# A mixture-of-experts transformer in float32: the first stages in two halves of the images, and second expert layers with features on the partitions

## What was changed

The first stages are done in two parts, nine images (tiles 0 to 2) and seven (tiles 3 to 5). The images' rows of the second part stand on partitions 64 to 105. The transposes, the copies, the embedding's matmuls, the first normalisation, the first attention and the statistics of the second normalisation are issued per part, in an order that interleaves the two.

In the dense experts, experts 0, 1 and 7 keep the second layer by token. For experts 2 to 6 the gates are multiplied into the hidden numbers (`weigh`), and the second layer takes 64 output features as weights and moves 296 tokens; the two halves of the tokens go to the two halves of the partitions, and all five experts accumulate in three banks. For this the gates are transposed, written to memory and read back to all 128 partitions. After expert 6 the three banks are copied to `turned`, transposed back by token in 18 transposes, and added to `a` around expert 7. Some semaphores are merged, the loops over expert pairs are unrolled, and the counts of the matmuls that only keep TensorE busy change (`keep_clock`).

```diff
 LN_EPS = 1e-5
 FAR = 1e30
+PLAIN, TURNED = 2, 5
 
 RT = 64
...
+        gates = wa[:, 0:TURNED * NTOK].rearrange("p (e n) -> p e n", e=TURNED)
+        gateT = w2_cols[0:TT * NE, 0:TR]
...
+        def image_part(half):
+
+            b0, b1 = IMAGES[half]
+            return slice(64 * half, 64 * half + (b1 - b0) * WP)
+
+        def patch_cols(half):
+            b0, b1 = IMAGES[half]
+            return slice(b0 * WP * WP, b1 * WP * WP)
+
+        def patch_rows(half, part, v):
...
-        def emb_in(m, n):
-            return ps[0:KH, 4 + 2 * m + n, 0:288].rearrange("p (x b y) -> p b y x", x=3, b=B)
+            return xin[image_part(half), n * part:n * part + n, 3 * v:3 * v + 3, :].rearrange("p r v c -> p v r c")
+
+        def emb_out(m, half):
+            b0, b1 = IMAGES[half]
+            return xT[:, m, 0:NTOK].rearrange("p (b s) -> p b s", s=S)[:, b0:b1, 1:S]\
+                .rearrange("p b (y x) -> p b y x", y=WP)
+
+        def emb_in(m, half):
+            b0, b1 = IMAGES[half]
+            return ps[0:KH, 4 + 2 * half + m, 0:(b1 - b0) * WP * WP].rearrange("p (x b y) -> p b y x", x=WP, y=WP)
+
+        def pairs(half):
+
+            lo = half * (TT // 2)
...
@@ -416,10 +443,12 @@
         def _(sp):
             load(sp, cst[:, :], consts[:, 0:NKEEP], "ld_cst")
             xd = w["x"].rearrange("b (v r) x c -> (b v) r (x c)", v=WP)
-            for k in range(4):
-                load(sp, xin[:, 4 * k:4 * k + 4].rearrange("p r v c -> p r (v c)"), xd[:, 4 * k:4 * k + 4], f"ld_x{k}")
-                if k == 0:
-                    load(sp, wproj[:], w["L0_tok_W_proj"].rearrange("(k p) d -> p k d", p=128), "ld_wproj")
+            for half, (b0, b1) in enumerate(IMAGES):
+                for k in range(2):
+                    load(sp, xin[image_part(half), 8 * k:8 * k + 8].rearrange("p r v c -> p r (v c)"),
+                         xd[b0 * WP:b1 * WP, 8 * k:8 * k + 8], f"ld_x{2 * half + k}")
+                    if half == 0 and k == 0:
+                        load(sp, wproj[:], w["L0_tok_W_proj"].rearrange("(k p) d -> p k d", p=128), "ld_wproj")
             for i, n in enumerate(("ln1_g", "ln1_b", "ln2_g", "ln2_b")):
                 for k in range(2):
...
             for e in range(NE - 2):
                 sp.wait_ge(sem("ffn_z"), e * 4 + 4)
                 down_load(sp, e % 2, e + 2)
+                if e == PLAIN - 1:
+                    sp.wait_ge(sem("gateT"), 1)
+                    for tt in range(TT):
+                        load(sp, gate_list[:, tt], gateT[NE * tt:NE * tt + NE], "st_place")
+                    sp.wait_ge(sem("st_place"), 16 + 16 * TT)
+                    for i in range(TURNED):
+                        row = gate_list[PLAIN + i].rearrange("t p -> (t p)")[0:NTOK]
+                        load(sp, gates[:, i], rowb(row, 128), "ld_gate")
                 sp.wait_ge(sem("ffn_y_mm"), e * TT + TT)
...
-        def embed(pe, mm, k):
-            for v in range(2):
-                pe.wait_ge(sem(f"patches_copied{v}"), k + 1)
+        def embed(pe, mm, half, k):
+            i, cols = half * KT + k, patch_cols(half)
+            pe.wait_ge(sem(f"patches_copied{i % 2}"), i // 2 + 1)
             for m in range(2):
-                for n in range(2):
-                    ins = mm(ps[0:KH, 4 + 2 * m + n, 0:288], wproj[:, k, KH * m:KH * m + KH],
-                             patT[:, k, 288 * n:288 * n + 288], k == 0, k == KT - 1)
-                    if k == KT - 1:
-                        ins.then_inc(sem("emb_mm"), 1)
+                ins = mm(ps[0:KH, 4 + 2 * half + m, 0:cols.stop - cols.start], wproj[:, k, KH * m:KH * m + KH],
+                         patT[:, k, cols], k == 0, k == KT - 1)
+                if k == KT - 1:
+                    ins.then_inc(sem("emb_mm"), 1)
 
 
...
+            def patch_transposes(half, k):
+                i, part = half * KT + k, image_part(half)
+                n = part.stop - part.start
+                for v in range(2):
+                    pe.wait_ge(sem(f"patches_rows{v}"), half * XP + (128 * k + 127) // (PDIM // XP) + 1)
+                if i >= 4:
+                    pe.wait_ge(sem(f"patches_copied{i % 2}"), (i - 4) // 2 + 1)
+                for v in range(WP):
+                    ins = pe.transpose(ps[:, i % 4, n * v:n * v + n], patches[part, v, 128 * k:128 * k + 128],
+                                       idn[part, part])
+                ins.then_inc(sem("patches_tp"), 1)
+
+            def embedded_rows(half):
+                pe.wait_ge(sem("emb_cols"), 2 * half + 2)
+                for bank, tiles in pairs(half):
+                    for i, tt in enumerate(range(tiles.start, tiles.stop)):
+                        for c in range(2):
+                            ins = pe.transpose(ps[0:TR, bank, D * i + KH * c:D * i + KH * c + KH],
+                                               xT[:, c, TR * tt:TR * tt + TR], idn[0:KH, 0:KH])
+                ins.then_inc(sem("emb_tp"), 1)
...
+            def first_features(half):
+                tiles = half_tiles(half)
+                for i, tt in enumerate(range(tiles.start, tiles.stop)):
+                    pe.wait_ge(sem("rows"), tt + 1)
+                    for c in range(2):
+                        ins = pe.transpose(ps[0:KH, 2 * half + c, TR * i:TR * i + TR],
+                                           t[:, tt, KH * c:KH * c + KH], idn[0:TR, 0:TR])
+                ins.then_inc(sem("tp"), 1 + half)
+
+            def first_qkv(half):
+                pe.wait_ge(sem("cols"), 1 + 2 * half)
+                W3 = D + 2 * HD
+                for bank, tiles in pairs(half):
+                    for i, tt in enumerate(range(tiles.start, tiles.stop)):
+                        for k in range(2):
+                            ins = mm(ps[0:TR, bank, W3 * i:W3 * i + W3], xT[:, k, TR * tt:TR * tt + TR],
+                                     wqkv0[:, k, :], k == 0, k == 1)
+                ins.then_inc(sem("qkv0_mm"), 1)
...
             for k in range(KT):
-                for v in range(2):
-                    n = 2 * k + v
-                    pe.wait_ge(sem(f"patches_rows{v}"), (128 * k + 127) // (PDIM // XP) + 1)
-                    if n >= 4:
-                        pe.wait_ge(sem(f"patches_copied{v}"), k - 1)
-                    for i in range(3):
-                        ins = pe.transpose(ps[:, n % 4, KH * i:KH * i + KH],
-                                           patches[:, 3 * v + i, 128 * k:128 * k + 128], idn[0:KH, 0:KH])
-                    ins.then_inc(sem("patches_tp"), 1)
-                if k == 0:
+                patch_transposes(0, k)
+                if k == 1:
                     pe.wait_ge(sem("ld_wproj"), 16)
                 if k >= 1:
-                    embed(pe, mm, k - 1)
-            embed(pe, mm, KT - 1)
-
-            pe.wait_ge(sem("emb_cols"), 4)
-            for j in range(TT // 2):
-                for i in range(2):
-                    for c in range(2):
-                        ins = pe.transpose(ps[0:TR, j, D * i + KH * c:D * i + KH * c + KH],
-                                           xT[:, c, TR * (2 * j + i):TR * (2 * j + i) + TR], idn[0:KH, 0:KH])
-                ins.then_inc(sem("emb_tp"), 1)
-
-
-            keep_clock(7, 5)
-            to_features("ln1", t)
+                    embed(pe, mm, 0, k - 1)
+            embed(pe, mm, 0, KT - 1)
+            patch_transposes(1, 0)
+            patch_transposes(1, 1)
+            embed(pe, mm, 1, 0)
+            embedded_rows(0)
+            for k in range(2, KT):
+                patch_transposes(1, k)
+                embed(pe, mm, 1, k - 1)
+            embed(pe, mm, 1, KT - 1)
+            first_features(0)
+            embedded_rows(1)
             pe.wait_ge(sem("ld_att0"), 16 * N_ATT0)
-            W3 = D + 2 * HD
-            for tt in range(TT):
-                pe.wait_ge(sem("cols"), 3 * TURN["ln1"] + tt // 2 + 1)
-                for k in range(2):
-                    ins = mm(ps[0:TR, 3 + tt // 2, W3 * (tt % 2):W3 * (tt % 2) + W3],
-                             xT[:, k, TR * tt:TR * tt + TR], wqkv0[:, k, :], k == 0, k == 1)
-                if tt % 2:
-                    ins.then_inc(sem("qkv0_mm"), 1)
-
-
-            keep_clock(7, 18)
+            first_qkv(0)
+            first_features(1)
+            first_qkv(1)
+
+
+            keep_clock(0, 18)
             to_features("ln2", t)
             pe.wait_ge(sem("ld_small"), 16 * N_SMALL)
...
-            def expert_pair(e2, last):
-                for u in range(2):
-                    e = e2 * 2 + u
-                    if not (last and u):
-                        hidden(1 - u, e2 + u, e * 4 + 4)
-                    pe.wait_ge(sem("ffn_z"), e * 4 + 4)
-                    pe.wait_ge(sem(f"ld_up_{u}"), e2 * 16 + 16)
-                    for tt in range(TT):
-                        if tt >= 2:
-                            pe.wait_ge(sem("ffn_y"), e * TT + tt)
-                        else:
```

(275 more changed lines are left out.)

145 lines of the change are left out of this document (63 added, 82 removed).

## The program it belongs to

```python
h = concat([cls, patches(x) @ W_proj + b_proj]) + pos         # 16x16x3 patches: 768 -> 192

def attn0(x):
    y = layernorm(x, g1, b1)
    q, k, v = y @ Wq + bq, y @ Wk + bk, y @ Wv + bv           # 12 query heads, one key, one value head
    q, k = rope(q), rope(k)                                   # 16 numbers per head
    p = softmax(einsum("bshd,bsgd->bshg", q, k) / 4)          # within a token, over the heads
    x = x + (p @ v)
    return x + top1_experts(layernorm(x, g2, b2))             # 8 experts, 192 -> 768 -> 192
h = h + attn0(ln(h))

def dense_experts(x):                                         # every expert for every token
    gates = top2_normalised(softmax(gelu(x @ w1 + b1) @ w2 + b2))
    z = gelu(einsum("bsh,ehd->bsed", x, down_w) + down_b)     # 8 experts, 192 -> 256
    y = einsum("bsed,edh->bseh", z, up_w)                     # 256 -> 192
    return layernorm(x + einsum("bseh,bse->bsh", y, gates), gamma, beta)
h = h + dense_experts(ln(h))
h = h + attn1(ln(h))                                          # 12 heads over the 37 tokens of an image
h = h + slot_experts(ln(h))                                   # 64 slots, each with its own 192 -> 768 -> 192
```

## Where the time went without the edit

| | us |
|---|---|
| measured, median of three | 438.44 |
| the profiled execution's own time | 439.46 |
| span of its profile | 437.5 |
| TensorE busy in matmuls | 380.4 (87%) |
| VectorE busy | 146.9 (34%) |
| ScalarE busy | 116.1 (27%) |
| GpSimd busy | 88.2 (20%) |

### Profiler output for the unedited kernel

One profiled execution on the slowest core, in us unless ns is written; L12 is line 12 of the kernel. 1 busy time (PEld: TensorE's weight loads), 2 busy tenths in 40 slices (PEclk: granted clock), 3 DMA queues, 4 the chain that ended last, 5 costly groups with the idle time before them and its releaser, 6 DMA issues.

```text
span 437.5 us, 7918 instructions
## 1 busy us (share of the span) xinstructions
PE 380.4 (87%) x3070; PEld 262.4 (60%) x3070; DVE 146.9 (34%) x416; ACT 116.1 (27%) x262; POOL 88.2 (20%) x165
## 2 busy tenths in 40 slices
PE   2989889999999899999889899798989966688955
PEld 2757566766676577787566567456556624344534
DVE  2256860112216444233925765751110110101011
ACT  2214221333410542321024562432220220112010
POOL 2023217000054000000245710432320320212000
PEclk9999959999999999999969999699999999779996
DMA  8259971640011031328993003959999999999981
GB/s 239 56 129 397 317 232 41 136 98 19 18 32 21 2 90 54 100 63 321 427 424 142 0 2 103 406 179 412 424 418 423 419 421 420 423 419 417 416 334 43
DMA packets 30486, 98.90 MB, mean 226 GB/s; under 512 B 8197, under 2 KB 18118, under 8 KB 23805
## 3 DMA queue, kind: packets, MB, share of 16 engines
q1 hardware_dynamic: 28671, 97.44, 59.7%
q0 software_dynamic: 1536, 0.93, 1.0%
q10 hardware_dynamic: 253, 0.17, 0.1%
HBM read 95.88 MB, written 2.63 MB: 225 GB/s over the span
## 4 chain that ended last, share of the span: by engine, by line
PE 45%; DMA 16%; issue 14%; DVE 10%; POOL 6%; SPq 4%; ACT 4%; ACTq 0%; DVEq 0%; POOLq 0%
PE ps L568 41%; DMA fc<-in_L_ffn_fc_weight 14%; SPq L302 4%; POOL xsorted L1705 2%; POOL rs L1659 2%; DMA fc<-in_x 2%; PE ps L582 1%; POOL ht L1710 1%; DMA ht<-ysorted,place 1%; PE ps L1012 1%; ACT fc L1469 1%; PE ps L692 1%; DVE st L1067 1%; DVE shared L1098 1%; DVE mv L1071 1%
## 5 line engine op out<-in xcount | busy, mean ns | idle before, releaser
L568 PE MATMUL ps<-fc 128*111 128x192 f32 (+8 forms) x668 | 105.2, 376 | 2.6 <-ACT fc L1544 1.2
L568 PE MATMUL ps<-fc,shared 128*32 128x192 f32 (+3 forms) x1232 | 76.8, 381 | 19.3 <-DMA fc<-in_L_ffn_fc_weight 17.0
L568 PEld LDWEIGHTS ps<-fc 128*64 128x64 f32 (+5 forms) x668 | 71.7, 156 | 31.4 <-issue 19.7
L568 PEld LDWEIGHTS ps<-fc,shared 128*32 128x32 f32 (+2 forms) x1232 | 40.7, 116 | 51.0 <-issue 27.4
L568 PE MATMUL ps<-cst 128*128 128x384 f32 x96 | 33.7, 504 | 0.0
L1635 ACT ACTIVATE shared<-ps 128x384 f32<-128x384 f32 x16 | 7.0, 488 | 92.5 <-PE ps L568 92.5
L1278 DVE SCALAR_TENSOR_TENSOR a<-ps,shared,a 111x192 f32<-111x192 f32 x48 | 20.1, 418 | 32.1 <-PE ps L568 31.9
L568 PE MATMUL ps<-xT,fc 64*128 64x296 f32 x192 | 26.3, 418 | 1.0 <-ACT fc L1599 1.0
L1426 DVE COPY shared<-ps 128x333 f32<-128x333 f32 x8 | 4.0, 506 | 66.7 <-PE ps L1005 66.7
L1750 POOL TENSOR_TENSOR shared<-shared,cst 111x128 f32<-111x128 f32 x48 | 17.6, 402 | 43.1 <-PE ps L1005 43.1
L1658 POOL TENSOR_SCALAR ve<-mv 111x3 f32<-111x3 f32 x12 | 2.3, 196 | 118.8 <-DVE mv L1071 118.2
(11 more groups left out here) (230 smaller groups left out, 465.5 us busy)
## 6 DMA issues: line engine op xcount, KB each, us to landing
fc<-in_L_ffn_fc_weight SPq DMA_DIRECT2D x33, 1152.0 KB, 25.1
fc<-in_L_ffn_fc_weight SPq DMA_DIRECT2D x21, 1536.0 KB, 21.4
fc<-in_L_attn_W SPq DMA_DIRECT2D x4, 1152.0 KB
fc<-in_L_attn_W SPq DMA_DIRECT2D x4, 768.0 KB
fc<-in_L_ffn_down_w SPq DMA_DIRECT2D x16, 192.0 KB, 3.3
fc<-in_x SPq DMA_DIRECT2D x4, 432.0 KB, 7.2
fc<-in_L_attn_W SPq DMA_DIRECT2D x4, 384.0 KB
fc<-in_L_ffn_up_w SPq DMA_DIRECT2D x8, 192.0 KB, 2.4
```

The source lines that it names most:

```text
L568: return pe.matmul(o, l, r, start=start, stop=stop, **k)
```

## Forecast, written ahead of the run

TensorE was taken to bound the embedding and dense experts, with engine hand-overs limiting 26.5 to 52.2 us. The sum was 438.4 - 2.8 - 3.1 = 432.5 us, range 428.5 to 437.5.

## On the chip

Slower: a run takes 0.79% more time than it did.

The changed kernel takes 441.70 us (median of 20 runs, 438.81 to 445.65), the kernel before 438.35 us in 20 runs taken with them: a ratio of 1.0079, 95% interval 1.0051 to 1.0106. It is 0.8% slower, where 432.5 us was forecast.

What follows compares the result with a forecast made beforehand.

Steps and rivals of the forecast that it cites:

- The first term: First stages, to 52.2 us: halves fill about half of 6.3 us of hand-overs, less some overhead; 2.8 us saved.
- a wait that the prediction had dismissed: Dense experts: the gates' way through memory was said to have several microseconds of slack, so no wait was charged.
- the second term: Dense experts: five turned second layers save 5.2 us, the last expert pays 2.1 us; net 3.1 us saved.
- The step that failed: Patch embedding: same matrix work, start about a microsecond sooner, narrower transposes in 12 steps; not expected to finish earlier.
- a start a microsecond sooner: Patch embedding: in halves it can start about a microsecond sooner, set against 12 steps of six narrower transposes.
- The overlap that was hoped for: 26.5 to 52.2 us: one half's arithmetic fills the other's hand-overs, about half of 6.3 us; 2.8 us after some overhead.
- several microseconds of slack: Dense experts: claimed for VectorE's gating and the gates' way through memory, so neither was charged.
- extra work for the last expert: Last dense expert: six more VectorE additions at 0.42 us and 18 transposes, some hidden; 2.1 us charged.
- the very sum of the prediction: Dense experts: 5 x 1.04 = 5.2 us saved, less 2.1 us for the last expert; net 3.1 us.
- Later stages: Behind the dense experts: claimed to follow TensorE and shift with it, with no gain or loss of their own.
- The rival named in the prediction: Turned layers: pairs don't run side by side, 6.5 us per expert instead of 4.3; about 449 us; slower had chance 0.08.

Runs made afterwards that it cites:

- halves kept at the high level: First stages in halves, dense experts as in the kernel before, plus ten matmuls keeping TensorE busy in idle time: 441.54 us against 439.81, ratio 1.0103.
- the kernel with TensorE kept busy: The changed kernel plus five matmuls that only keep TensorE busy, around the first patch transposes: 437.28 us, kernel before 439.62, ratio 0.9961.

## Afterwards

### Why the prediction was wrong

It forecast 432.5 us as 2.8 us less in the first stages and 3.1 us less in the dense experts. The first term had the wrong sign: in the profile of the changed kernel the tokens' places in the top-1 experts, with which these stages end, are known at 74.1 us instead of 63.4. And a wait that the prediction had dismissed ate the second term in its own stage.

**The main cause is the halves.** With the first stages in halves and the dense experts as before the kernel took 447.0 us where the kernel before took 439.8 (medians; four runs, 441.7 to 451.4). The same step shows in two other pairs of kernels that differ in the first stages alone. With five turned experts the ratio to the kernel before goes from 0.9926 to 1.0079, with four from 0.9860 to 0.9989, that is by 1.5% and 1.3% (by the medians over all executions, 1.1% both times). The step that failed is the one that expected the embedding to end no later than before, because "its matrix work is the same", and at the clock level of before.

**The embedding's own work is the term that was mis-sized.** The prediction saw that narrower transposes come twice as often, set them off against a start a microsecond sooner, and charged TensorE nothing. At the high level one slice of pixels costs the halves 0.50 + 1.27 us and 0.50 + 1.02 us, together 3.29 us; in the kernel before it cost 0.50 + 1.94 = 2.44 us. Six slices make 5.1 us. Six transposes took 0.50 us with 96, with 54 and with 42 columns, so half the columns saved nothing; and four matmul instructions of 324 and four of 252 columns take 2.29 us where eight of 288 took 1.94 for the same columns. That second excess isn't explained here.

**The clock level wasn't asked for.** The prediction priced every matmul of the first stages at the high level. In the changed kernel's profile four matmul instructions of 324 columns took 2.40 us in the first half's embedding, and 1.27 us (start to start of what follows) where TensorE had been kept busy from 3.6 us on; that moved the end of the embedding from 37.3 to 29.7 us and the whole from 1.0079 to 0.9961 of the kernel before. And while the parts change hands, from 37.3 to 44.2 us, TensorE is busy for 4.15 of 6.90 us, the granted clock falls to half, and the second part's query, key and value matmuls take 4.55 us instead of 2.49. The kernel before had 24 such matmul instructions in one row behind five busy matmuls, at the high level.

How much the clock costs differs between executions and isn't settled. In the changed kernel's profile the level rose at 27.1 us by the first clock record of its trace, with halves alone at 14.0, with halves and four turned experts at 15.9, though TensorE was busy without a gap from about 10 us in all three. So the places came 3.9 to 9.8 us later than with ten busy matmuls in TensorE's idle time. These matmuls gave 5.5 us on halves alone (447.0 to 441.5) and 2.3 us with four turned experts (440.4 to 438.1) by the medians over all executions, but nothing in the latter pair by the ratios (0.9989 and 0.9993). The Trainium skill ("TensorE: Matmul & The Clock Gate", What's actually happening) says that the monitor runs free of the kernel's start, so that the moment of the rise varies, by 0.5 us in its measurements; here it varied by 13 us, so that this alone doesn't explain it. The same page (Part 4: PE-mode transpose) says that transposes don't count as busy in the same way. That fits a TensorE that is busy for 17.80 of 17.80 us and stays low, with a quarter of the time in transposes; but halves alone had the same mix and rose early, so no run here shows that it was the transposes.

**The overlap that was hoped for is there, and smaller than it looks.** From the end of the embedding to the known places the kernel before took 63.4 - 25.6 = 37.8 us, and halves kept at the high level 63.9 - 29.4 = 34.5 us. Of these 3.3 us, 1.2 are clock: the 24 matmul instructions that choose the top-1 expert took 3.88 us at a granted clock of 0.59 in the one and 2.42 at the high level in the other. The same first stages with these matmuls at the high level (2.65 us) took 65.4 - 28.8 = 36.6 us, so the overlap gained 2.1 us, where 2.8 net of its costs was forecast.

**What the halves lose at the high level stays open.** 5.1 us lost and 3.3 gained leave 1.8 us, and 441.5 less 439.8 is 1.7; but that they agree is chance. The profile of the kernel before is the earliest of four with its first stages: halves kept at the high level have the places at 63.9 and 64.3 us, the first stages of before at 63.4, 65.2, 65.4 and 65.7. By these rows the halves would be no slower; the executions say 0.4% and 0.6% by the medians (441.5 against 439.8; 438.1 against 435.5 with four turned experts on both sides) and 1.0% to 1.3% by the ratios. No row shows where that goes.

**The dense experts: price right, slack wrong.** A turned expert takes 6.34 us instead of 7.58, a gain of 1.24 where 1.04 was forecast; five make 6.2 us. But "several microseconds of slack" for the gates was never added up. From the gates' transpose to their return went 14.0 us: 2.5 us for the copy and until the issuing engine was through with four other transfers, 2.0 us to issue six stores, 1.4 until the last had landed, and 8.1 for five loads. TensorE had 10.9 us of other work. It waited 3.90 us, its clock fell, and the first turned expert took 2.67 us more: 6.6 us lost of 6.2 gained. With about 1.2 us of extra work for the last expert, where 2.1 were charged, the stage came to 57.2 us against 55.6. With four turned experts the wait is gone and the stage takes 52.5 us, 3.1 less than before. That it is the very sum of the prediction is luck: the prediction had five experts at 1.04 us less 2.1, the kernel four at 1.24 less 1.8, 0.6 of it a new gap of TensorE. With the first stages of before the four turned experts took 435.5 us where the kernel before took 439.8. Taking the wait away gave 0.6% to 0.9% of the whole, with halves and without, less than the 4.7 to 5.2 us of the stage's rows.

**Later stages didn't only shift.** Five turned experts with the first stages of before were timed at 0.9926 of the kernel before (0.9876 to 0.9976), although their stage is 2.1 us longer. What lies behind the dense experts gave that back: 222.0 us against 226.4 there, and 218.6 and 218.8 in the two other kernels with five turned experts, where the seven kernels without them took 224.0 to 227.8. In those seven the clock falls again about 10 us behind the dense experts, for 6.8 us; in the three it fell at the wait for the gates instead, and then for only 3.4 us (in one) or not at all in that place. So a part of what the wait costs comes back, and by these ten profiles that goes with the kernel and not with the single execution; why one fall takes the place of the other no run here shows. The two extra busy matmuls of the diff don't do it: alone they gave 1.0029 (0.9991 to 1.0066). The unrolled loops and the merged semaphores weren't tried alone.

**The rival named in the prediction** (pairs in different columns that don't run side by side, 6.5 us for a second layer) is refuted: 24 turned instructions take 3.21 us, no more than the 3.27 us of the first layer.

### What to carry to other kernels

A stage cut in halves is priced by instructions, not by columns: what has a fixed cost per instruction (transposes, small VectorE pieces) is paid twice, and it must be charged to the engine that bounds the stage. Before work is handed round in smaller parts, look at where the busiest engine will idle and at what level its clock will be behind that; five idle-time matmuls gave back 1.2% of the changed kernel here. And slack for a trip through memory is a sum (queue ahead of the issue, issue, landing, issue, landing) against the work that needs no result of it; here 14.0 against 10.9 us, and one expert's distance took the stage from 2.1 us above the kernel before to 3.1 us below it. And a single profile of a kernel can mislead: the same first stages ended 2.3 us apart in four of them, and a sum that closes on a single pair of profiles can close by chance.

### What the hardware showed

- The clock column says 1.00 for stretches ahead of the first clock record. From 9.8 to 27.6 us it said so while the matmul instructions took 0.60 us each, against 0.32 in the kernel with TensorE kept busy, and the first record stands at 27.1 us. The durations decide. The Trainium skill ("TensorE: Matmul & The Clock Gate", Seeing it yourself) says that single clock records aren't to be fully trusted and are to be cross-checked; this case's trace gives a reason, in that the records are missing ahead of the first rise.
- TensorE that is never idle can stay at the low level: 17.80 us busy of 17.80, and the first sign of the high level is the group from 23.57 us (eight matmul instructions in 4.11 us instead of 4.8). The same order of work rose at 14.0 and 15.9 us in the profiles of two other kernels.
- Six transposes back to back took 0.50 us with 96, with 54 and with 42 columns, all at the high level.
- The same work behind the dense experts takes between 218.6 and 227.8 us in ten profiles. The stretch at the end of the weights' stream, for example, first in the kernel before, then in the changed one:

```profile
426.50:433.00 6.50, 5.91 (x36) 4.53 (x36) 0.92 (x2) 0.49 (x1) 0.00 (x0) 0.50 0.10 26
```

```profile
434.00:440.50 6.50, 3.31 (x36) 2.49 (x36) 1.47 (x3) 0.49 (x1) 0.00 (x0) 0.97 0.25 70
```

The same 36 matmul instructions are busy for 5.91 us at the low level and for 3.31 us at the high one.
